# A decoder layer: value banks, ScalarE order, loads and roundings of the input stage, and the order of scores in self attention

### What is the reference?

```python
def reference(x, ctx, ...):
    qkv = x @ qkv_w.T + qkv_b                        # (4, 1024, 768), split to q, k, v of 16 heads
    q, k = apply_rotary(q, cos, sin), apply_rotary(k, cos, sin)
    attn = softmax(einsum('bhqd,bhkd->bhqk', q, k) * 16 ** -0.5)
    x = layernorm(x + einsum('bhqk,bhkd->bhqd', attn, v) @ proj_w.T + proj_b)
    x = layernorm(x + cross_attention(x, ctx, Wq, Wk, Wv, Wo, bo))
    w1q, w2q = weight_quant(w1), weight_quant(w2)    # round(w / mean|w|) to -1, 0, 1
    h = silu(depthwise_conv1d(act_quant(x) @ w1q, conv_w, conv_b))
    return layernorm(x + act_quant(h) @ w2q)
```

### What was edited?

- Inputs: the values get four PSUM banks in place of two; ScalarE adds the bias of tile n + 3 before it copies the values of tile n, and no longer after the second part. The banks of values later serve the cross matrices.
- The values are stored with 17 columns a head in place of 32, in one array of rows that the groups read by columns; the multiply reads 32 columns from there on, past the head's own.
- Most input loads are issued during the 16 tiles, near their use, and the operands of the first group part by part.
- The sums of absolute weights move from VectorE to ScalarE, their totals to the start of the phase of maxima, and the roundings between the maxima; the first group's first half of maxima is turned and stored within the first stage.
- Self attention: a step is now maxima, values, maxima and four scores in a row for the step after next. Scores lie in two double banks with one exponential for 1024 columns, exponentials in four buffers, maxima in three single banks with one reduction for 512 columns.

```diff
...
-        v_ext = sb("v_ext", [P, 2, 2, H, VW])
+        v_ext = sb("v_ext", [P, 2, 2, H, D + 1])
...
-        v_ps = ps("v_ps", [P, 2, 2, C])
-        cross_ps = ps("cross_ps", [P, 2, HALF])
+        v_ps = ps("v_ps", [P, 4, 2, C])
...
+            def later_inputs(n):
+                if n == 0:
+                    load(xT[1][:], by_chunk(t["xT"][1]), x_in[1])
+                if n == 4:
+                    load(w_raw[:, 0].rearrange("p (c n) -> p c n", c=CC), by_chunk(t["w1T"]), ffn_in)
+                if n == 5:
+                    load(w_raw[:, 1].rearrange("p (c n) -> p c n", c=FT), by_chunk(t["w2T"]), ffn_in)
+                if n == 9:
+                    projection_inputs()
+                if n == 11:
+                    cross_inputs()
+                if n == 13:
+                    load(wqT[:], by_chunk(t["wqT"]), products_in)
+                if n == 14:
+                    load(wo[:], by_chunk(t["wo"]), products_in)
...
-                for e in range(2):
-                    sp.dma_start(t["values"][b, :, 2 * m + e].rearrange("g p x -> p g x"),
-                                 v_ext[:, n % 2, e].rearrange("p (g h) x -> p g (h x)", g=NG)).then_inc(v_out[n % 2], 16)
+                sp.dma_start(t["v_rows"][b, 2 * m:2 * m + 2].rearrange("e p x -> p e x"),
+                             v_ext[:, n % 2].rearrange("p e h x -> p e (h x)")).then_inc(v_out[n % 2], 16)
...
-                    load_qk(sp, t, u["q0"], u["k0"], 0, 0, group_in)
+                if 6 <= n < 6 + PARTS:
+                    load_qk(sp, t, u["q0"], u["k0"], 0, 0, group_in, (n - 6,))
+                later_inputs(n)
...
+                if st == ROWS_AT:
+                    sp.wait_ge(turned, 3)
+                    store_max_rows(sp, u["q0"], max_rows_t, 0, rows_out)
...
-                if n >= 2:
-                    pe.wait_ge(v_ext_done, n - 1)
+                if n >= 4:
+                    pe.wait_ge(v_ext_done, n - 3)
                 for e in range(2):
                     tok = (2 * m + e) * P
                     for c in range(CC):
-                        mm = nc.tensor.matmul(v_ps[:, n % 2, e], x[:, c, tok:tok + P],
+                        mm = nc.tensor.matmul(v_ps[:, n % 4, e], x[:, c, tok:tok + P],
...
+            def weight_totals():
+                pe.wait_ge(v_ext_done, TILES)
+                pe.wait_ge(ones_done, 2)
+                pe.wait_ge(abs_done, 2)
+                nc.tensor.matmul(v_ps[:, 2, 0, 0:2], ones[:], abs_sum[:], start=True, stop=True).then_inc(total_done, 1)
+                pe.wait_ge(projection_in, 80)
+                for c in range(CC):
+                    mm = nc.tensor.matmul(v_ps[:, 3, 0], v_column[:, c:c + 1].to_broadcast([P, P]), u["projT"][:, c],
+                                          start=(c == 0), stop=(c == CC - 1))
+                mm.then_inc(bias_done, 1)
...
             for n in range(TILES):
                 tile(n)
             pe.wait_ge(small_in, 48)
+            weight_totals()
...
+            def sum_weights(n):
+                if n == 0:
+                    act.wait_ge(ffn_in, 32)
+                else:
+                    act.wait_ge(abs_done, 1)
+                nc.scalar.activation(sizes[:], w_raw[:, n], ACT.Abs, accum_out=abs_sum[:, n:n + 1]).then_inc(abs_done, 1)
...
                 first_part(n)
+                if n + 3 < TILES:
+                    add_bias(n + 3)
                 take_values(n)
                 second_part(n)
-                if n + 3 < TILES:
-                    add_bias(n + 3)
+                if n in (10, 12):
+                    sum_weights(n // 2 - 5)
...
+            between = {2: (scale_weights, 0), 5: (scale_weights, 1), 8: (cap_weights, 0), 11: (cap_weights, 1),
+                       20: (floor_weights, 0), 23: (floor_weights, 1)}
...
-            dve.wait_ge(ffn_in, 32)
-            for n in range(2):
-                sum_weights(n)
+            weight_scales()
             for n in range(32):
                 take_max(n)
-            round_weights()
-            dve.wait_ge(bias_done, 1)
-            nc.vector.tensor_tensor(u["proj_b"][:], for_max[:, 0, 1, 0:C], u["proj_b"][:], ALU.add).then_inc(bias_added, 1)
+                if n in between:
+                    step, which = between[n]
+                    step(which)
+                if n == 15:
+                    turn_rows()
...
-        probs = sb("probs", [P, 2, HG, HALF], F32)
+        v = [sb(f"v{n}", [P, KT * HG * (D + 1) + VW - D - 1], F32) for n in range(2)]
+        probs = sb("probs", [P, 4, HG, HALF], F32)
...
-        scores = ps("scores", [P, 3, HALF])
-        for_max = ps("for_max", [P, 2, 2, HALF])
+        scores = ps("scores", [P, 2, 2, HALF])
+        for_max = ps("for_max", [P, 3, HALF])
...
-                pe.wait_ge(max_taken, PAIRS * (NG * b + gl - 1) + n + 1)
+                first = 1 if (gl, n) == (0, 0) else 0
+                pe.wait_ge(max_taken, MAXIMA * (NG * b + gl - 1) + 2 * n - 1 + first + 2)
                 for odd in range(2):
                     h = 2 * pair + odd
                     rows = main_rows(h)
-                    mm = nc.tensor.matmul(for_max[:, n % 2, odd], q[gl][rows, half, h, tile * P:(tile + 1) * P],
+                    mm = nc.tensor.matmul(for_max[:, (MAXIMA * gl + 2 * n + odd) % 3],
+                                          q[gl][rows, half, h, tile * P:(tile + 1) * P],
                                           k[gl][rows, h, keys * HALF:(keys + 1) * HALF], start=True, stop=True)
-                mm.then_inc(max_scores, 1)
-
-            def form_scores(b, gl, w):
-
-                half, tile, h = w // 32, w // 4 % 8, w % 4
-                if w % 32 == 0:
+                    mm.then_inc(max_scores, 1)
...
+            def form_scores(b, gl, step):
+                half, tile = step // 8, step % 8
+                if step % 8 == 0:
                     pe.wait_ge(max_in[half], MAX_ROWS_LOAD * (NG * b + gl + 1) + 1)
-
-                pe.wait_ge(exp_done, unit_before(b, UNITS * gl + w) + 3)
-                nc.tensor.matmul(scores[:, (UNITS * gl + w) % 3], k[gl][0:KT_ROWS, h, tile * P:(tile + 1) * P],
-                                 q[gl][0:KT_ROWS, half, h], start=True, stop=True).then_inc(scores_done, 1)
+                for pair in range(2):
+                    pe.wait_ge(exp_done, UNITS * (NG * b + gl) + 2 * step + pair - 1 + 2)
+                    for odd in range(2):
+                        h = 2 * pair + odd
+                        mm = nc.tensor.matmul(scores[:, pair, odd], k[gl][0:KT_ROWS, h, tile * P:(tile + 1) * P],
+                                              q[gl][0:KT_ROWS, half, h], start=True, stop=True)
+                    mm.then_inc(scores_done, 1)
...
                 for step in range(1, 17):
-                    score(step, 2)
+                    if not last:
+                        max_pair(*following, 2 * step - 2)
                     values(b, gl, step - 1)
                     if not last:
-                        max_pair(*following, 2 * step - 2)
-                    score(step, 3)
-                    score(step + 1, 0)
-                    if not last:
                         max_pair(*following, 2 * step - 1)
-                    score(step + 1, 1)
-
-            for w in range(6):
-                form_scores(0, 0, w)
+                    if step < 15:
+                        form_scores(b, gl, step + 1)
+                    elif not last:
+                        form_scores(*following, step - 15)
...
-            def take_max(b, gl, n):
-
+            def take_max(b, gl, m):
+                n, odd = m // 2, m % 2
                 half, pair, tile, keys = n // 16, n // 8 % 2, n // 2 % 4, n % 2
-                dve.wait_ge(max_scores, PAIRS * (NG * b + gl - 1) + n + 1)
-                first = 8 * pair + tile
-                nc.vector.tensor_reduce(halves[:, half, first:first + 5:4, keys], for_max[:, n % 2], AX.X,
+                at = 8 * pair + 4 * odd + tile
+                dve.wait_ge(max_scores, MAXIMA * (NG * b + gl - 1) + m + 1)
+                nc.vector.tensor_reduce(halves[:, half, at, keys:keys + 1], for_max[:, (MAXIMA * gl + m) % 3], AX.X,
                                         ALU.max).then_inc(max_taken, 1)
...
+            def exponential(b, gl, step, pair):
+                act.wait_ge(scores_done, UNITS * (NG * b + gl) + 2 * step + pair + 1 + 1)
+                if pair == 0:
                     act.wait_ge(pv_done, 16 * (NG * b + gl) + step + 1)
-                nc.scalar.activation(probs[:, step % 2, h], scores[:, (UNITS * gl + w) % 3], ACT.Exp,
+                nc.scalar.activation(probs[:, step % 4, 2 * pair:2 * pair + 2], scores[:, pair], ACT.Exp,
                                      scale=float(D) ** -0.5).then_inc(exp_done, 1)
...
```

(118 more changed lines are left out.)

58 lines of the change are left out of this document (32 added, 26 removed).

### What does the profiler show before the change?

How to read it: one execution, slowest core, us unless ns; L and a number is a source line. 1 busy time by engine, 2 the same in 40 slices (tenths; PEclk the granted TensorE clock), 3 DMA queues, 4 the chain that set the end, 5 groups by cost and what they waited for, 6 DMA issues and landing times. The chain is left out here.

```text
span 1733.3 us, 23049 instructions
## 1 busy us (share of the span) xinstructions
PE 1397.1 (81%) x6745; PEld 614.7 (35%) x6758; DVE 1279.1 (74%) x1707; ACT 933.7 (54%) x1512; POOL 382.5 (22%) x343
## 2 busy tenths in 40 slices
PE   6665786999899998999999967988767786867623
PEld 3333431222122221222222235655555554645402
DVE  3454567888788887888888435779877977887566
ACT  2333254777677776777767831237514751663270
POOL 0000000000000000000010023436474546446355
PEclk8878798999899999999999989998889888988756
DMA  9556553322112222222210240040013001000000
GB/s 300 194 158 201 188 190 101 79 56 54 45 41 55 56 55 58 57 56 57 56 51 24 56 123 15 1 131 1 1 57 100 0 0 58 25 1 1 25 0 25
DMA packets 111040, 119.28 MB, mean 69 GB/s; under 512 B 17544, under 2 KB 89672, under 8 KB 110408
## 3 DMA queue, kind: packets, MB, share of 16 engines
q1 hardware_dynamic: 108360, 109.42, 21.8%
q10 hardware_dynamic: 2560, 8.39, 1.3%
HBM read 69.13 MB, written 39.98 MB: 63 GB/s over the span
## 5 line engine op out<-in xcount | busy, mean ns | idle before, releaser
L793 DVE TENSOR_REDUCE halves<-self_for_max 128x2 f32<-128x1024 f32 x480 | 565.7, 1220 | 96.3 <-PE self_for_max L717 96.3
L851 ACT ACTIVATE self_probs<-self_scores 128x512 f32<-128x512 f32 x1024 | 530.5, 605 | 180.0 <-PE self_scores L729 176.4
L743 PE MATMUL self_acc<-self_probs,self_v 128*32 128x512 f32 x2048 | 277.1, 613 | 0.9 <-ACT self_probs L851 0.7
L1095 PE MATMUL tok_y_ps<-tok_vo,tok_pT 128*128 128x256 f32 (+1 forms) x640 | 168.4, 425 | 31.3 <-DVE tok_rp L1369 29.5
L729 PE MATMUL self_scores<-self_q,self_k 112*128 112x512 bf16 x512 | 158.9, 386 | 6.5 <-ACT self_probs L851 4.0
L1095 PEld LDWEIGHTS tok_y_ps<-tok_vo,tok_pT 128*128 128x128 f32 (+1 forms) x640 | 136.9, 217 | 64.6 <-DVE tok_rp L1369 25.7
L1051 PE MATMUL tok_s_ps<-tok_qk,tok_rT 128*128 128x462 f32 (+1 forms) x384 | 142.2, 521 | 5.4 <-DVE tok_e L1393 3.3
L779 POOL TENSOR_TENSOR x<-x,proj_b 128x2048 f32<-128x2048 f32 x1 | 4.5, 4526 | 614.1 <-DMA x<-in_x 614.1
L1211 ACT COPY tok_pT<-tok_t_ps 128x512 f32<-128x512 f32 (+1 forms) x96 | 46.3, 514 | 149.9 <-PE tok_t_ps L1080 148.9
L1080 PE MATMUL tok_t_ps<-ident,tok_e 128*128 128x128 f32 x320 | 57.6, 324 | 81.9 <-POOL tok_e L1297 53.5
L729 PE MATMUL self_scores<-q,k 112*128 112x512 bf16 x256 | 83.2, 402 | 24.1 <-DMA q<-self_max_rows_t 13.8
(11 more groups left out here) (161 smaller groups left out, 1978.4 us busy)
## 6 DMA issues: line engine op xcount, KB each, us to landing
parts<-qkv_part SPq DMA_DIRECT2D x48, 256.0 KB, 2.5
qkv_swapped<-qkv_plain ACTq DMA_DIRECT2D x32, 256.0 KB, 2.4
values<-qkv_v_ext SPq DMA_DIRECT2D x32, 256.0 KB, 3.4
self_v<-values SPq DMA_DIRECT2D x16, 512.0 KB, 4.9
self_q<-parts SPq DMA_DIRECT2D x96, 64.0 KB, 2.7
self_k<-parts SPq DMA_DIRECT2D x96, 64.0 KB, 2.4
cross_qk<-qkv_plain SPq DMA_DIRECT2D x8, 616.0 KB, 3.3
cross_rows<-qkv_swapped SPq DMA_DIRECT2D x8, 616.0 KB
```

The costliest lines, as they stand in the source:

```text
L743: mm = nc.tensor.matmul(acc[VW * h:VW * (h + 1)], v[gl % 2][:, tile, h], probs[:, step % 2, h], start=(tile == 0), stop=(tile == 7), tile_ ...
L793: nc.vector.tensor_reduce(halves[:, half, first:first + 5:4, keys], for_max[:, n % 2], AX.X, ALU.max).then_inc(max_taken, 1)
L851: nc.scalar.activation(probs[:, step % 2, h], scores[:, (UNITS * gl + w) % 3], ACT.Exp, scale=float(D) ** -0.5).then_inc(exp_done, 1)
L1095: mm = nc.tensor.matmul(y_ps[:], pT[rows, k % 2, j], vo[rows, j], start=(j == 0), stop=(j == JT - 1))
```

### How long did it take before?

| what | us |
|---|---|
| median of 3 runs | 1734.05 (1732.83 to 1734.27) |
| profiled execution: time, span in the trace | 1735.08, 1733.3 |
| 40 to 80 us (inputs): busy TensorE, VectorE, ScalarE | 27.53, 23.04, 12.73 of 40; granted clock 0.79 |
| 500 to 700 us (self attention): the same | 193.38, 169.10, 147.46 of 200; granted clock 0.98 |
| 940 to 1733 us (mostly token layers): the same | 573.72, 566.27, 351.93 of 793; granted clock 0.86 |

### What was predicted before the run?

The prediction took a serial ScalarE-TensorE loop to bound the input tiles and TensorE to bound self attention. Gains of 45 (tiles), 17 (sums, roundings, early store) and 5 (self attention) sum to 67 us, so 1667 us, range 1635 to 1700.

### Faster or slower?

The edit saved 2.6% of the run time.

The changed kernel takes 1687.9 us (median of 4 runs, 1683.4 to 1691.3) against 1733.5 before; the ratio is 0.9735 with a 95% interval of 0.9711 to 0.9759. The span of the profiled execution fell from 1733.3 to 1685.1 us.

| stretch | before, us | after, us | change |
|---|---|---|---|
| start to the end of the last split (16 tiles) | 195.7 | 159.3 | -36.4 |
| from there to the first maximum | 4.3 | 4.2 | -0.1 |
| the phase of maxima: the first group's 32 row maxima, with the cross matrices | 65.3 | 79.1 | +13.8 |
| from there to self attention's first maximum | 21.2 | 13.5 | -7.7 |
| 15 groups with maxima of the next group | 688.3 | 676.0 | -12.3 |

The account below looks back on a forecast made before the run.

Parts of the forecast that it names:

- The loop in the input stage: Input projection: a serial loop gives 11.11 us a tile; cutting it gives 7.5 to 8.5, saving some 45 us over about 14 tiles.
- a possible limit: Input projection: once the loop is cut, TensorE is the limit, or the transfers, into which the later loads now fall.
- The order of ScalarE: Input projection: the bias ahead of the copy, together with four banks of values, cuts the serial loop.
- Sums, roundings and the early store of the row maxima: First stage: sums (4.47 us) to ScalarE, 8.2 us at the end into VectorE's waits, half the maxima stored early: about 17 us.
- Self attention: TensorE is the limit; both engines come out at about 2.7 us a step: 5 us gained over 240 steps, 20 either way.
- The price of a short reduction: Self attention on VectorE: a 512-wide reduction should take about 0.65 us, between 0.42 for 256 and 1.18 for 1024 columns.
- the pace of 2.7 us: Self attention on VectorE: four reductions make a step 2.6 us, and 2.7 with the combining of the maxima.
- The base: Self attention before the change: a step takes 2.36 + 0.36 = 2.72 us of VectorE.
- four scores in a row save a change of kind: Self attention on TensorE: the matmuls stay, and four scores in a row leave one change of kind fewer in a step.
- The strongest way to a slower kernel: Self attention: reductions of 0.69 us with 0.36 us waiting make a step 3.12 us, adding 96 us: 1768; chance of slower 0.06.

### Why the prediction came true, and which terms were mis-sized

The main cause of the 46 us gained is that the values of the input stage got four PSUM banks in place of two. That cut a loop in which TensorE waited for ScalarE's copy in nearly every tile (14 waits, 56.3 us in all), and the 16 tiles ended 36 us sooner, at 159.3 us in place of 195.7. With two banks and ScalarE's old order put back, and all else as changed, the last tile ended 40 us later and the kernel took 1730 us, nearly the time before. With the old order alone put back it took 1692 us, so the banks make the difference.

- **The loop in the input stage** was forecast from the timeline (copy, values, queries and keys, bias: 11.11 us a tile), and it was there. The forecast put the new tile at 7.5 to 8.5 us and the gain at 45 us. Both were mis-sized. A tile runs at 5.87 us, the pace of VectorE's five operations, and not at TensorE's. TensorE's work, 7.3 us in the tile that the forecast read, took 5.2 us in the changed kernel: before, the values stood behind a wait of 3.99 us and ran at a granted clock of 0.55 (3.47 us), and the queries and keys at 0.94; after, both ran without pauses at 1.00 (values 1.89 us). But three times TensorE waited 9 to 13 us for the next batch's tokens, 34 us in all, so 36 us were gained. These loads stood in the queue's program behind stores that wait for VectorE: TensorE had finished the first batch's four tiles at 31 us, and the queue was held until VectorE had split the first of them in its bf16 parts at 36.8 us. With the loads moved ahead the tiles ended another 30 us sooner and the kernel took 1656 us. The forecast named the transfers as a possible limit; it was the order of issue.
- **The order of ScalarE** (the bias ahead of the copy) was named beside the banks as what cuts the loop. It wasn't needed: with four banks and the old order the tiles ended at 159.5 us, as with the new one.
- **Sums, roundings and the early store of the row maxima** were forecast to give 17 us. This is the step that failed. Before, 90.8 us lay between VectorE's last split of a tile and self attention's first maximum, after, 96.8: 6 us lost. Removed work was counted as time gained, though VectorE wasn't what this stretch waited for. The sums of the weights (4.47 us) left VectorE, and the first stage's first maximum came only 0.1 us sooner after the last split, as VectorE now waits 3.72 us there for TensorE. The roundings (8.2 us) left the end, but VectorE waits 6.75 us there for the stage to close, so only 2.2 us were gained from the last maximum to this close. Behind it 5.5 us more were gained, where one half of the maxima is left to be turned in place of two; this reading of the rows has no run of its own. More than all this was lost in the phase of maxima ahead of the close, in which the first group's 32 row maxima and the matrices of cross attention are formed: it grew from 65.3 us at a granted clock of 0.92 to 79.1 at 0.87. The early store of the row maxima is one reason: the queue stood at it, ScalarE waited 6.5 us for the stores behind it, and with that store moved behind them the longest wait was 1.8 us and the phase 71.8 us at a clock of 0.90. In a run with the store early and the clock at 0.91 the phase took 76.6 us, so by estimate some 5 of the 13.8 us are this store's. A longer wait for the stores of the last tiles' parts (12.5 us of ScalarE in place of 8.6) is likely another reason; no run takes it out. How the rest divides stays open.
- **Self attention** was forecast at 5 us gained, with 20 either way; it gained 17: 12.3 in the 15 groups and 4.3 in the last. With its old code put back these stretches took 19.6 us more. The price of a short reduction was right (0.65 forecast, 0.647 measured), and so was the pace of 2.7 us with the combining of the maxima once in eight steps, now 21.50 us for eight. The base was wrong: before, eight steps took 22.12 us and not 8 x 2.72 = 21.76, as one of them took 3.08 us where VectorE combined the maxima. Thirty times the 0.62 us between them would be 18.6; 12.3 were gained, and 4.4 of the difference lie in the first group, which took 48.8 us in place of 44.4. And the last group, which forms no maxima of a next group and was left out of the sum, gained 4.3 us; its old time came back with the old code, but what part of the new code gave it has no run of its own.
- **That four scores in a row save a change of kind** (from matmuls of scores to those of maxima or values, or back) held. Splitting them into one and three, with nothing else changed, raised the step from 2.62 to 2.81 us and the kernel to 1727 us. That is more than the 0.1 us of the change alone; by the releasers in the trace, TensorE then also waited for VectorE's reductions. The Trainium skill's page "TensorEngine Tiling (Array Packing)", section "Key Properties", says that a change of tiling mode drains the engine. The trace agrees in kind: a run of scores costs about 0.1 us beside its matmuls.
- **The strongest way to a slower kernel,** reductions of 0.69 us that each wait for a matmul, did not occur: in the changed order two matmuls of maxima come every 1.3 us, and in the steady steps VectorE takes 32 in 20.69 us without a gap. Its 0.69 us also rests on 1.04 ns a column, which needs the 1.22 us of a 1024-wide reduction alone; with the 1.18 us in a row that the forecast names it is 0.99 ns, and 0.67 us.

The errors partly cancelled: 9 us less from the tiles, 23 us less from the phase behind them, 12 us more from self attention, and 1 from the token layers make the 19 us between the forecast gain of 67 and the 48 of the two profiled spans. It is partly luck that the total came out as near: without the 12 us that self attention gave beyond its forecast, the kernel would have taken about 1700 us, the upper end of the range.

### What carries over to other kernels?

When a loop between engines is cut, look next at what was issued just in time for the slow pace: a load in a queue's program is as late as the slowest wait ahead of it. Work taken off an engine counts only where the phase waits for that engine, so look up each wait's releaser before adding the durations. Group matmuls of one kind, and space the rest so that the engine which empties their banks stays fed.

### What did the runs show of the hardware?

- The phase of maxima and cross matrices, with the same instructions, took 79.1 us in the changed kernel and 76.6 with the scores split, at a mean granted clock of 0.87 and 0.91, and 88.8 to 91.9 us at 0.72 to 0.77 in four other runs. TensorE was busy for 55 to 58 us of it in the first two and for 68 to 71 in the four. With the old self attention, which begins only behind this phase, the clock was 0.60 over the first 50.8 us, near the lower of the two levels (1.2 of 2.4 GHz), though TensorE was busy for 45.8 of them. TensorE's wait ahead of the phase doesn't tell the two apart: it was 22.7 us in the changed kernel (0.87) and 22.0 us in that run. So this stage differs by 10 to 15 us between executions together with the clock, and what sets the clock there stays open. In their profiled executions it accounts for most of what the two runs that put back the two banks and the old self attention took beyond their own stretches.
- Cutting a reduction in two pays its fixed part twice: 1220 ns for 1024 columns and 685 for 512, so about 150 ns that don't depend on the columns (2 x 685 - 1220), of which a part overlaps in a row (0.647 us each). The Trainium skill's page "VectorE: DVE Perf Modes", section "The TRN2 errata — SBUF-src ops pay a fixed extra latency per instruction", has 120 cycles at 0.96 GHz beside the columns in its table for a source in PSUM, and a measured fixed term of about 150 cycles for a copy within SBUF. By the table the estimate for these two reductions, which read PSUM, is 658 and 1192 ns. The rows measured 27 and 28 ns more, and they decide: the fixed term here is nearer to the 150 cycles, 156 ns.
